# Attention scores from high and low parts of q and k, with the output products in slots 2, 3, 6 and 7

## The chip, the cores and the metric

One core of a Trainium2 chip runs the whole program in one launch. The metric is device time in microseconds (us). The core's engines are named as the profile names them: PE (TensorE, the matrix engine; PEld are its weight loads), DVE (VectorE), ACT (ScalarE), POOL (GpSimd), and SP (SyncE), which issues most transfers. They run side by side and wait for each other on semaphores.

## What is computed

Two decoder blocks in float32 over four sequences of 512 rows and 512 features, 16 heads of 32 features each:

```python
# block 0
ln_out = layernorm(x);  q, k, v = split(ln_out @ w_qkv + b_qkv)
x = x + merge(attention(q, k, v, ltor_mask)) @ w_ao + b_ao
ln_out = layernorm(x);  q = ln_out @ w_q + b_q;  k, v = split(encoder @ w_kv + b_kv)
x = x + merge(attention(q, k, v, cross_mask)) @ w_co + b_co
x = x + gelu(layernorm(x) @ w1 + b1) @ w2 + b2
# block 1: the same cross attention (with a mask over keys) and MLP, own weights
# attention: scores = einsum('bhqd,bhkd->bhqk', q, k) / sqrt(32), masked; softmax; @ v
```

## The kernel before

**Units.** The work is cut into units of one sequence: units 0 to 3 are the self attention of block 0, 4 to 7 its cross attention, 8 to 15 its MLP in two halves, 16 to 19 the attention of block 1 (kind "keys"), 20 to 27 its MLP. Attention units run in two chains, 0 to 7 and 16 to 19; units 0 and 16 open a chain, 7 and 19 end one. Units 0 to 7 have a full mask ("masked" units below), units 16 to 19 only a vector over the keys. There are 12 attention units.

**Slots.** An attention unit has 16 slots. Slot s handles one quad: four heads (group j = s // 4) times one block of 128 query rows. On every engine a slot is written out by hand in `attention_slot`, so the order of the program is the order of the work. PE in slot s: `scores` (L846 to L858) of this quad; `values` (L860) of the quad two slots back; then four times `item_turn` (L830, four 128x128 transposes of one head's probabilities of the quad before) followed by a quarter of a linear job (`linear`, L879); then transposes of reciprocals (slots 0, 4, 8, 12) and of input tiles. `scores` multiplies 32 rows (one head) of float32 q and k; the four heads of a quad stand in four groups of 32 rows and write four banks of PSUM.

**Linear jobs.** `jobs_in(u, s)` says which job a slot has: q or k of head group j, v of a row tile, or o, the output product of the unit before. Each is 12 matmuls of 128x512: all linear products split both factors into a high part of type fp32r and a low part (x minus high, fp32r again), and `three` (L731) adds high*high, high*low and low*high. Slots 0 to 3 hold q1, k1, q2, k2; slots 4 to 7 the four o jobs; 8 and 9 k3, q3; 10 to 15 v0, v1, v2, k0, q0, v3 of the next unit. Nearly every job uses PSUM bank 7, so a job waits in `bank_clear` until the one before it has been read out.

**The other engines in a slot.** ACT (L1237 on): evict the job of the slot before (`evict`, L1166, which writes q or k as float32 with bias, L1181), `exponent` of items 2 and 3 of the quad before, copy the transposed probabilities of its items 0 and 1 to `pT` (`copy_item`, L1189), exponent 0 of this quad, copy 2, exponent 1, copy 3, then reciprocals (L1205) and input tiles (L1160, L1164). DVE (L1051 on): `add_residual` (L989) for an o job of the slot before, `mask_scores` (L999: scale and mask of all four heads out of PSUM, in masked units only), then per head the sum with the additive mask and the row minimum (L1021; L1015 straight from PSUM in "keys" units). Between these stand `tile_low` (L973), `normalise` (L1035, slots 1, 5, 9, 13), `context_low` (L1041) and the layer norm statistics. PE must find the four copies of a quad done before its `values`. The o jobs wait in `out_part` for `ctx_lo`, all four `context_low` of the unit; the last of them stands in slot 2 of the next unit, its `context_high` (L1213) on ACT at slot 2 too.

**What the change touches.** `OUT_AT` (L32), `jobs_in` (L59), `Plan`, the buffers q32 and k32 (whole float32 q and k, all four head groups), `bank_clear`, `scores`, the DVE's `attention_slot` and `mlp_unit`, ACT's `evict` (L1166) and `attention_slot`, and the opening of both chains.

Of the kernel before, what the change touches and what calls it, by code (L numbers as in the profile page):

```python
# [4 lines left out]
P = 128  # L5
# [3 lines left out]
KT = D // P  # L9
# [21 lines left out]
TURN_AT = 3  # L31
OUT_AT = 4  # L32
CTX_AT = 8
# [25 lines left out]
def jobs_in(u, s):  # L59

    opens = u in OPENS
    if s < 4:
        if opens:
            return [[("v", u, 0), ("v", u, 1)], [("v", u, 2), ("v", u, 3)], [("q", u, 1)], [("k", u, 1)]][s]
        return [[("q", u, 1)], [("k", u, 1)], [("q", u, 2)], [("k", u, 2)]][s]
    if s < 8:
        if opens:
            return [[("q", u, 2)], [("k", u, 2)], [], []][s - 4]
        return [("o", u - 1, s - OUT_AT)]
    if s < 10:  # L70
        return [[("k", u, 3)], [("q", u, 3)]][s - 8]
    if u in ENDS:
        return []
    n = u + 1
    return [[("v", n, 0)], [("v", n, 1)], [("v", n, 2)], [("k", n, 0)], [("q", n, 0)], [("v", n, 3)]][s - 10]

# [44 lines left out]
class Plan:  # L121


    def __init__(self):
        self.t_no, self.a_no, self.d_no = {}, {}, {}
        self.x_no, self.ln_no = {}, {}
# [12 lines left out]
        def job(key, bank):  # L139
            numbers = self.d_no if key[0] in "od" else self.a_no  # L140
            numbers[key] = len(numbers)
            self.before[key] = on[bank]
            self.bank_of[key] = bank
            on[bank] = key
# [16 lines left out]
        for chain in CHAINS:  # L161
            job(("q", chain[0], 0), 0)
            job(("k", chain[0], 0), 1)
            for u in chain:
                for s in range(QUADS):
                    quad = QUADS * body_of(u) + s
                    opening = u in OPENS and s == 0
                    if not opening:
                        entry(("p", G * (quad - 1)))
                        entry(("p", G * (quad - 1) + 1))  # L170
                    amid, ends = tiles_in(u, s)
                    if amid:
                        tile(amid)
                    if not opening:
                        entry(("p", G * (quad - 1) + 2))
                        entry(("p", G * (quad - 1) + 3))
# [51 lines left out]
def xattn_program(nc, ins, out):  # L228
# [3 lines left out]
    plan = Plan()  # L232
    t_no, a_no, d_no, x_no, ln_no = plan.t_no, plan.a_no, plan.d_no, plan.x_no, plan.ln_no
    piece_no, low_no, pieces = plan.piece_no, plan.low_no, plan.pieces
# [48 lines left out]
    with ctx:  # L283
        def sb(name, shape, dt=f32):
            return nc.alloc_sbuf_tensor(name, shape, dt)

        def sem(name):
            return ctx.enter_context(nc.semaphore(name))

        arena = (nc.sbuf_base + 31) // 32 * 32  # L290
        q32 = sb("q32", [P, NG, S])
        k32 = sb("k32", [P, NG, S])
        mask = sb("mask", [P, TT, S])
# [55 lines left out]
        d_done = sem("d_done")  # L349
        d_free = sem("d_free")  # L350
        s_done = sem("s_done")
        s_free = sem("s_free")
# [83 lines left out]
        def _(sp):  # L436
# [43 lines left out]
            def attention_slot(u, s):  # L480
# [14 lines left out]
                if kind == "mlp":  # L495
                    if 4 <= s < 8:
                        load_tile(("l", n, s - 4))
                    if 12 <= s < 14:
                        load_tile(("l", n + 1, 2 * s - 24))
                        load_tile(("l", n + 1, 2 * s - 23))  # L500
                if u not in OPENS and OUT_AT < s <= OUT_AT + TT:
                    store("o", u - 1, s - OUT_AT - 1)
                if s == 10:
# [224 lines left out]
        def _(pe):  # L728
# [7 lines left out]
            def bank_clear(key):  # L736
                before = plan.before[key]
                if before is None:
                    return
                if before[0] in "od":  # L740
                    pe.wait_ge(d_free, d_no[before] + 1)
                else:
                    pe.wait_ge(a_free, a_no[before] + 1)
# [102 lines left out]
            def scores(u, s):  # L846
                j, qt = divmod(s, TT)
                quad = QUADS * body_of(u) + s
                if qt == 0:
                    pe.wait_ge(a_free, max(a_no["q", u, j], a_no["k", u, j]) + 1)  # L850
                if quad:
                    if KINDS[u // B] == "keys":
                        pe.wait_ge(rowmin_done, G * quad)
                    else:
                        pe.wait_ge(s_free, quad)
                for g in range(G):
                    h = slice(HD * g, HD * (g + 1))
                    mm(bank(SCORE + g), q32[h, j, qt * P:(qt + 1) * P], k32[h, j, :], start=True, stop=True)\  # L858
                        .then_inc(s_done, 1)

# [88 lines left out]
            for chain in CHAINS:  # L949
                for kt in range(KT):  # L950
                    qk_part(("q", chain[0], 0), kt)
                for kt in range(KT):
                    qk_part(("k", chain[0], 0), kt)
                for u in chain:
# [7 lines left out]
        def _(dve):  # L962
# [82 lines left out]
            def hidden_low(u, m):  # L1045
# [3 lines left out]
                    .then_inc(h_lo, 1)  # L1049

            def attention_slot(u, s):  # L1051
                opens = u in OPENS
                base = NG * body_of(u)
                amid, ends = tiles_in(u, s - 1) if s else (None, [])
                if amid:
                    tile_low(amid)
                if not opens and OUT_AT < s <= OUT_AT + TT:
                    add_residual(("o", u - 1, s - OUT_AT - 1))
                if KINDS[u // B] != "keys":
# [4 lines left out]
                for tile in ends:  # L1064
                    tile_low(tile)
                if s == 2 and not opens:
                    context_low(base - 1)
                if s in (10, 14):
# [34 lines left out]
            def mlp_unit(u):  # L1103
# [14 lines left out]
                for t in range(TT):  # L1118
                    add_residual(("d", u, t))
                    if u == 4 * B - 1 and t < 2:  # L1120
                        tile_low(("e", n, 2 * t))
                        tile_low(("e", n, 2 * t + 1))
                if u == 4 * B - 1:
                    for piece in slot_pieces(4, 2):
                        weight_low(piece)

            for t in range(TT):
# [16 lines left out]
            weight_low((0, 1, 2))  # L1144
            weight_low((0, 1, 3))
            for chain in CHAINS:
                for u in chain:
# [7 lines left out]
        def _(act):  # L1155
# [12 lines left out]
            def evict(key):  # L1168
# [4 lines left out]
                if what == "v":  # L1173
# [3 lines left out]
                    return  # L1177
                if u not in OPENS:
                    act.wait_ge(s_done, G * (QUADS * (body - 1) + TT * (i + 1)))
                name, c = biases[u // B][0 if what == "q" else 1]  # L1180
                nc.scalar.activation((q32 if what == "q" else k32)[:, i, :], src, ACT.Identity, bias=vec(name, c + i))\  # L1181
                    .then_inc(a_free, 1)

# [55 lines left out]
            def attention_slot(u, s):  # L1239
# [10 lines left out]
                if s == CTX_AT:  # L1250
                    context_high(base)
                if s % TT == 2 and s != 6 and not (u in OPENS and s == 2):
                    context_high(base + s // TT - 1)
# [15 lines left out]
                for tile in ends:  # L1269
                    stage(tile)  # L1270

            def turn_over(u):
# [24 lines left out]
            def mlp_unit(u):  # L1297
# [17 lines left out]
                if u == 4 * B - 1:  # L1315
# [15 lines left out]
                    weight_high((4, 2, 3))  # L1331
                    evict(("k", n, 0))
                else:
                    for piece in late:
# [26 lines left out]
            opening_high(10)  # L1361
            opening_high(11)
            for chain in CHAINS:
                for u in chain:
# [32 lines left out]
```

## Time and profile before

| | us |
|---|---|
| median of 3 runs (2242.87 to 2246.73) | 2243.06 |
| the profiled execution, its own time | 2244.65 |
| its span | 2242.9 |
| PE busy | 2124.6 (95%) |
| ACT busy | 1489.4 (66%) |
| DVE busy | 1308.6 (58%) |
| POOL busy | 765.0 (34%) |

The span runs from the first to the last instruction of the profile; its own time is 1.75 us more. Busy shares are means over stages with different limits; the timeline view shows single instructions with start, duration, engine and line, and in brackets the idle time of the engine before one, with what ended it. Where several alike stand in a row ("x4"), the duration is that of the stretch. Durations of neighbours overlap a little, so the distance of two starts is what one costs. float32r operands are printed as f32 in some columns. By the starts of the score groups on PE, plain slots last 6.77 us, slot 0 and others with a transposed tile 7.20; in unit 5 slot 2 starts at 642.53, slot 9 at 691.5 (it lasts 8.16), slot 10 at 699.7 (8.82), slot 14 at 732.8 (6.82) and slot 15 at 739.6 (6.94); in unit 0 slots 2 and 3 last 6.77 and 7.88, in unit 16 6.76 and 7.61.

### The profile page before, as it was taken

The page shows a single profiled execution, that of the slowest core. Times are in us where ns is not written, and L with a number is a line of the kernel's source. Part 1 is how long each engine was busy: PE and PEld are TensorE (multiplying, and loading weights), DVE is VectorE, ACT ScalarE, POOL GpSimd, SP SyncE. Part 2 cuts the span into 40 slices and gives each one's busy share as a digit, 9 for nine tenths or more (in the row PEclk, how much of TensorE's full clock was granted, in tenths as well). Part 3 has the DMA queues.
Part 4 walks back from the last instruction along what each step waited for, and adds up shares of the span by engine and source line. Part 5 has one row for each costly group of instructions (what it writes and reads, how often), then busy time and mean ns, then how long its engine had stood idle before and what let it go on. Part 6 is the DMA issues. An engine that isn't in the chain of part 4 may idle for free.

```text
span 2242.9 us, 44136 instructions
## 1 busy us (share of the span) xinstructions
PE 2124.6 (95%) x16897; PEld 1606.8 (72%) x16897; DVE 1308.6 (58%) x2449; ACT 1489.4 (66%) x3396; POOL 765.0 (34%) x713
## 2 busy tenths in 40 slices
PE   5999999989999999889999999999999979999999
PEld 3677777757677776667887877677777758877787
DVE  4888888887888888863343234454545453333331
ACT  4888888888888888872333235888888883235321
POOL 3412122171433224354554234140404154347320
PEclk9999999999999999999999999999999999999999
DMA  5001010021111111303123223010101122223111
GB/s 165 11 1 58 1 61 27 30 75 49 53 58 45 47 48 44 100 29 103 57 92 120 77 94 113 7 53 26 54 20 59 44 86 66 78 92 110 60 52 52
DMA packets 73719, 135.55 MB, mean 60 GB/s; under 512 B 8252, under 2 KB 8872, under 8 KB 73512
## 3 DMA queue, kind: packets, MB, share of 16 engines
q1 hardware_dynamic: 71784, 129.59, 17.5%
q10 hardware_dynamic: 1728, 3.15, 0.4%
q8 instruction: 137, 2.24, 0.4%
q14 instruction: 70, 0.57, 0.1%
HBM read 103.34 MB, written 29.36 MB: 59 GB/s over the span
## 4 chain that ended last, share of the span: by engine, by line
PE 74%; POOL 8%; DVE 8%; ACT 5%; issue 4%; DMA 0%; SPq 0%; ACTq 0%; POOLq 0%; DVEq 0%
PE psum L732 15%; PE psum L733 15%; PE psum L734 15%; PE psum L835 12%; PE psum L858 8%; PE psum L873 6%; POOL xin L599 5%; DVE probs L999 3%; PE psum L827 2%; DVE probs L1021 2%; ACT xin L1164 2%; POOL rstd L597 2%; ACT pT L1189 1%; ACT probs L1195 1%; DVE encT_lo L973 1%
## 5 line engine op out<-in xcount | busy, mean ns | idle before, releaser
L1195 ACT ACTIVATE probs<-probs,rowmin 128x512 f32<-128x512 f32 x768 | 550.9, 722 | 36.5 <-DVE rowmin L1021 33.7
L1189 ACT ACTIVATE pT<-psum 128x512 f32<-128x512 f32 x768 | 449.8, 594 | 133.1 <-PE psum L835 130.0
L835 PE MATMUL psum<-ident,probs 128*128 128x128 f32 x3072 | 471.0, 278 | 20.3 <-ACT pT L1189 16.4
L835 PEld LDWEIGHTS psum<-ident,probs 128*128 128x128 f32 x3072 | 364.4, 142 | 140.5 <-issue 62.4
L1021 DVE CUSTOM_DVE_ANT_0 probs<-probs,maskadd 128x512 f32<-128x512 f32 x512 | 382.4, 789 | 3.3
L999 DVE SCALAR_TENSOR_TENSOR probs<-psum,mask 128x2048 f32<-128x2048 f32 x128 | 293.1, 2290 | 135.1 <-PE psum L858 134.7
L1230 ACT ACTIVATE probs<-psum,vecs 128x512 f32<-128x512 f32 x128 | 88.1, 689 | 422.7 <-PE psum L734 422.7
L873 PEld LDWEIGHTS psum<-pT,v_sb 128*32 128x32 f32 x6144 | 159.8, 111 | 154.9 <-issue 84.9
L1048 DVE TENSOR_TENSOR hT_lo<-probs,hT_hi 128x512 fp32r<-128x512 f32 x128 | 99.4, 785 | 283.7 <-ACT hT_hi L1237 283.7
L599 POOL TENSOR_SCALAR xin<-xin,moments,rstd 128x512 f32<-128x512 f32 x108 | 245.1, 2270 | 11.8
L613 POOL COPY rspread<-rinv 128x512 f32<-128x512 f32 x48 | 40.4, 842 | 607.0 <-DVE rinv L1030 607.0
L989 DVE TENSOR_TENSOR res<-psum,res 128x512 f32<-128x512 f32 x112 | 76.9, 688 | 262.4 <-PE psum L734 262.0
L1015 DVE CUSTOM_DVE_ANT_0 probs<-psum,maskadd 128x512 f32<-128x512 f32 x256 | 163.6, 683 | 109.5 <-PE psum L858 109.5
L858 PE MATMUL psum<-k,q 32*128 32x512 f32 x1536 | 221.4, 646 | 5.8 <-ACT k L1181 3.5
L873 PE MATMUL psum<-pT,v_sb 128*32 128x128 f32 x6144 | 212.4, 280 | 8.4 <-ACT pT L1189 8.0
L732 PE MATMUL psum<-encT_hi,w_hi 128*128 128x512 f32 x448 | 194.0, 433 | 6.1 <-DVE encT_lo L973 6.1
L732 PE MATMUL psum<-w_hi,hT_hi 128*128 128x512 f32 x512 | 199.5, 390 | 0.0
L734 PE MATMUL psum<-w_hi,hT_lo 128*128 128x512 f32 x512 | 199.2, 389 | 0.0
L733 PE MATMUL psum<-w_lo,hT_hi 128*128 128x512 f32 x512 | 199.2, 389 | 0.0
L732 PE MATMUL psum<-yT_hi,w_hi 128*128 128x512 f32 x448 | 195.1, 436 | 0.0
L1164 ACT ACTIVATE xin<-psum,vecs 128x128 f32<-128x128 f32 x448 | 167.7, 459 | 27.4 <-PE psum L827 26.1
L589 POOL TENSOR_TENSOR w_lo<-w_raw,w_hi 128x512 fp32r<-128x512 f32 x84 | 118.0, 1422 | 174.5 <-ACT w_hi L1221 164.0
(78 smaller groups left out, 3715.3 us busy)
## 6 DMA issues: line engine op xcount, KB each, us to landing
resid<-res SPq DMA_DIRECT2D x96, 256.0 KB, 2.0
xin<-resid SPq DMA_DIRECT2D x96, 256.0 KB, 3.4
res<-resid SPq DMA_DIRECT2D x96, 256.0 KB, 3.8
xin<-in_ctx SPq DMA_DIRECT2D x32, 256.0 KB, 4.5
w_raw<-in_L_xattn_w SPq DMA_DIRECT2D x32, 256.0 KB, 3.7
xin<-in_x SPq DMA_DIRECT2D x16, 256.0 KB, 4.8
res<-in_x SPq DMA_DIRECT2D x16, 256.0 KB, 4.3
mask<-in_mask_Bx1xSxS_ff SPq DMA_DIRECT2D x16, 256.0 KB, 2.6
```

Source lines behind the costliest of these rows:

```text
L599: nc.gpsimd.tensor_scalar(xin[:, i, :], xin[:, i, :], moments[:, i, 0:1], rstd[:, i, 1:2], ALU.subtract, ALU.mult).then_inc(ln_norm, 1)
L732: mm(dst, lhs[0], rhs[0], start=first, stop=False)
L733: mm(dst, lhs[0], rhs[1], start=False, stop=False)
L734: return mm(dst, lhs[1], rhs[0], start=False, stop=last)
L835: end = nc.tensor.transpose(dst[:, kt * P:(kt + 1) * P], probs[:, n % PROBS, kt * P:(kt + 1) * P], ident[:, :])
L858: mm(bank(SCORE + g), q32[h, j, qt * P:(qt + 1) * P], k32[h, j, :], start=True, stop=True)\
L873: end = mm(psum[HD * g:HD * (g + 1), AV, qt * P:(qt + 1) * P], v_sb[:, body % 2, kt, c:c + HD], pT[:, g, kt, :], start=kt == 0, stop=kt == ...
L999: nc.vector.scalar_tensor_tensor(out=probs[:, half:half + G, :], in0=psum[:, SCORE:SCORE + G, :], scalar=-SCALE, in1=mask[:, s % TT, :].un ...
L1021: nc.vector.tensor_tensor_reduce(out=probs[:, n % PROBS, :], in0=probs[:, n % PROBS, :], in1=maskadd[:, s % TT, :], scale=1.0, scalar=3.0e ...
L1164: end = nc.scalar.activation(staged(key)[:, ft, :], src[:, ft, :], ACT.Identity, bias=vec(shift, ft), scale=vec(scale, ft))
L1189: nc.scalar.activation(pT[:, n % G, :, :].rearrange("p k q -> p (k q)"), psum[:, TRANS + e % 2, :], ACT.Copy)\
L1195: nc.scalar.activation(probs[:, n % PROBS, :], probs[:, n % PROBS, :], ACT.Exp, bias=rowmin[:, c:c + 1], scale=-1.0, accum_out=rowsum[:, c ...
```

## The change

Scores are made as three fp32r products like the linear jobs: high q * high k, high q * low k, low q * high k, 12 matmuls in a slot in place of four float32 ones. ACT's eviction of q and k writes the high part (fp32r) instead of the whole; a new instruction on DVE, `split_low`, reads the job's PSUM bank again, adds the bias and subtracts the high part. It stands at the start of DVE's slot behind a q or k job (slots 1, 2, 5, 6, 9, 10, 14 and 15), ahead of `mask_scores`. `scores` and the next user of the bank wait for it. The buffers hold two head groups in place of four. The o jobs move from slots 4 to 7 to slots 2, 3, 6 and 7, and q2 and k2 from 2 and 3 to 4 and 5; `context_high` and `context_low` of the last group move ahead (ACT: to the end of slot 1; DVE: ahead of the mask in slot 2), and the other `context_high` keep their slots 10 and 14. In the units that open a chain, q1 and k1 move ahead of slot 0.

```diff
-OUT_AT = 4
+OUT_AT = [2, 3, 6, 7]
...
+    if u in OPENS:
+        own = {0: [("v", u, 0), ("v", u, 1)], 1: [("v", u, 2), ("v", u, 3)]}
+    else:
+        own = {0: [("q", u, 1)], 1: [("k", u, 1)]} | {slot: [("o", u - 1, t)] for t, slot in enumerate(OUT_AT)}
+    own |= {4: [("q", u, 2)], 5: [("k", u, 2)], 8: [("k", u, 3)], 9: [("q", u, 3)]}
     n = u + 1
+    if u not in ENDS:
+        own |= {10: [("v", n, 0)], 11: [("v", n, 1)], 12: [("v", n, 2)], 13: [("k", n, 0)], 14: [("q", n, 0)],
+                15: [("v", n, 3)]}
+    return own.get(s, [])
...
-        q32 = sb("q32", [P, NG, S])
-        k32 = sb("k32", [P, NG, S])
+        qk_hi = [sb("q_hi", [P, 2, S], f32r), sb("k_hi", [P, 2, S], f32r)]
+        qk_lo = [sb("q_lo", [P, 2, S], f32r), sb("k_lo", [P, 2, S], f32r)]
...
-                if u not in OPENS and OUT_AT < s <= OUT_AT + TT:
-                    store("o", u - 1, s - OUT_AT - 1)
+                if u not in OPENS and s - 1 in OUT_AT:
+                    store("o", u - 1, OUT_AT.index(s - 1))
...
                     pe.wait_ge(d_free, d_no[before] + 1)
+                elif before[0] in "qk":
+                    pe.wait_ge(qk_lo_done, qk_no[before] + 1)
...
-                if qt == 0:
-                    pe.wait_ge(a_free, max(a_no["q", u, j], a_no["k", u, j]) + 1)
+                if u in OPENS and s == 0:
+                    pe.wait_ge(qk_lo_done, qk_no["k", u, 0] + 1)
+                elif qt == 0:
+                    pe.wait_ge(qk_lo_done, max(qk_no["q", u, j], qk_no["k", u, j]) + 1)
...
-                for g in range(G):
-                    h = slice(HD * g, HD * (g + 1))
-                    mm(bank(SCORE + g), q32[h, j, qt * P:(qt + 1) * P], k32[h, j, :], start=True, stop=True)\
-                        .then_inc(s_done, 1)
+                ts = slice(qt * P, (qt + 1) * P)
+                for i, (q_part, k_part) in enumerate(((qk_hi[0], qk_hi[1]), (qk_hi[0], qk_lo[1]), (qk_lo[0], qk_hi[1]))):
+                    for g in range(G):
+                        h = slice(HD * g, HD * (g + 1))
+                        end = mm(bank(SCORE + g), q_part[h, j % 2, ts], k_part[h, j % 2, :], start=i == 0, stop=i == 2)
+                        if i == 2:
+                            end.then_inc(s_done, 1)
...
-                for kt in range(KT):
-                    qk_part(("k", chain[0], 0), kt)
+                pe.wait_ge(vec_done, 1)
+                for key in (("k", chain[0], 0), ("q", chain[0], 1), ("k", chain[0], 1)):
+                    for kt in range(KT):
+                        qk_part(key, kt)
...
+            def split_low(key):
+                what, u, j = key
+                which = 0 if what == "q" else 1
+                name, c = biases[u // B][which]
+                dve.wait_ge(a_free, a_no[key] + 1)
+                nc.vector.scalar_tensor_tensor(out=qk_lo[which][:, j % 2, :], in0=bank(plan.bank_of[key]),
+                                               scalar=vec(name, c + j), in1=qk_hi[which][:, j % 2, :].bitcast(f32),
+                                               op0=ALU.add, op1=ALU.subtract).then_inc(qk_lo_done, 1)
...
-                if not opens and OUT_AT < s <= OUT_AT + TT:
-                    add_residual(("o", u - 1, s - OUT_AT - 1))
+                if not opens and s - 1 in OUT_AT:
+                    add_residual(("o", u - 1, OUT_AT.index(s - 1)))
+                for key in jobs_in(u, s - 1) if s else [] if opens else jobs_in(u - 1, QUADS - 1):
+                    if key[0] in "qk":
+                        split_low(key)
+                if s == 2 and not opens:
+                    context_low(base - 1)
                 if KINDS[u // B] != "keys":
                     mask_scores(u, s)
...
-                if s == 2 and not opens:
-                    context_low(base - 1)
...
                 if u == 4 * B - 1:
+                    split_low(("q", n, 0))
                     for piece in slot_pieces(4, 2):
                         weight_low(piece)
+                    split_low(("k", n, 0))
+                    split_low(("q", n, 1))
+                    split_low(("k", n, 1))
...
+            for what, j in (("q", 0), ("k", 0), ("q", 1), ("k", 1)):
+                split_low((what, 0, j))
...
-                if u not in OPENS:
-                    act.wait_ge(s_done, G * (QUADS * (body - 1) + TT * (i + 1)))
-                name, c = biases[u // B][0 if what == "q" else 1]
-                nc.scalar.activation((q32 if what == "q" else k32)[:, i, :], src, ACT.Identity, bias=vec(name, c + i))\
-                    .then_inc(a_free, 1)
+                if i >= 2:
+                    act.wait_ge(s_done, G * (QUADS * body + TT * (i - 1)))
+                elif body:
+                    act.wait_ge(s_done, G * (QUADS * (body - 1) + TT * (i + 3)))
+                which = 0 if what == "q" else 1
+                name, c = biases[u // B][which]
+                nc.scalar.activation(qk_hi[which][:, i % 2, :], src, ACT.Identity, bias=vec(name, c + i)).then_inc(a_free, 1)
...
-                if s % TT == 2 and s != 6 and not (u in OPENS and s == 2):
+                if s in (10, 14):
                     context_high(base + s // TT - 1)
...
+                if s == 1 and u not in OPENS:
+                    context_high(base - 1)
...
+            evict(("q", 0, 1))
+            evict(("k", 0, 1))
```

## Rows read from the trace of the kernel before

**Rows 1.** Windows, units 1, 5, 17: us, busy PE, PEld, DVE, ACT, POOL, clock, DMA.
```profile
156.63:270.37 113.74, 112.19 (x1121) 81.67 (x1120) 94.69 (x172) 97.24 (x229) 24.09 (x24) 1.00 0.08 29
628.24:746.56 118.32, 114.90 (x1138) 83.22 (x1137) 101.03 (x180) 100.97 (x238) 37.51 (x34) 1.00 0.16 51
1502.18:1617.84 115.66, 113.94 (x1138) 83.38 (x1137) 58.93 (x160) 98.50 (x233) 27.59 (x29) 1.00 0.12 38
```

**Rows 2.** Timeline of PE, slot 3 of unit 5: start us, us, engine, line.
```profile
649.29 1.14 PE L858 MATMUL psum<-k,q 32*128 32x512 f32 x8
650.36 1.08 PE L873 MATMUL psum<-pT,v_sb 128*32 128x128 f32 x32
651.38 0.66 PE L835 MATMUL psum<-ident,probs 128*128 128x128 f32 x4
651.79 0.48 PE L732 MATMUL psum<-encT_hi,w_hi 128*128 128x512 f32 x1
652.10 0.39 PE L733 MATMUL psum<-encT_lo,w_hi 128*128 128x512 f32 x1
652.33 0.39 PE L734 MATMUL psum<-encT_hi,w_lo 128*128 128x512 f32 x1
...
656.06 0.71 PE L858 MATMUL psum<-k,q 32*128 32x512 f32 x4
```

**Rows 3.** Groups by line: DVE shapes, count, busy us, mean ns, idle before.
```profile
L1041 DVE SCALAR_TENSOR_TENSOR ctxT_lo<-ctx,vecs,ctxT_hi 128x512 fp32r<-128x512 f32 x48 | 40.5, 844 | 9.3 <-ACT ctxT_hi L1213 9.3
L989 DVE TENSOR_TENSOR res<-psum,res 128x512 f32<-128x512 f32 x112 | 76.9, 688 | 262.4 <-PE psum L734 262.0
```

**Rows 4.** Timeline of ACT, slot 3 of unit 5.
```profile
649.40 0.69 ACT L1181 ACTIVATE q<-psum,vecs 128x512 f32<-128x512 f32 x1
...
653.69 0.72 ACT L1195 ACTIVATE probs<-probs,rowmin 128x512 f32<-128x512 f32 x1
...
655.58 0.59 ACT L1189 ACTIVATE pT<-psum 128x512 f32<-128x512 f32 x1
656.17 0.69 ACT L1181 ACTIVATE k<-psum,vecs 128x512 f32<-128x512 f32 x1
```

**Rows 5.** Timeline of DVE, slot 3 of unit 5.
```profile
650.58 2.29 DVE L999 SCALAR_TENSOR_TENSOR probs<-psum,mask 128x2048 f32<-128x2048 f32 x1 [1.24 <-PE psum L858]
652.90 0.69 DVE L1021 CUSTOM_DVE_ANT_0 probs<-probs,maskadd 128x512 f32<-128x512 f32 x1
...
655.36 0.08 DVE L1021 DVE_READ_ACCUMULATOR2_ANT rowmin<- 128x1 f32 x1
```

**Rows 6.** Timeline of ACT, unit 5: last context_high, in slot 2 (start 642.53).
```profile
645.31 0.72 ACT L1213 ACTIVATE ctxT_hi<-ctx,vecs 128x512 fp32r<-128x512 f32 x1
```

**Rows 7.** Timeline, unit 5, slot 9 and the start of 10.
```profile
692.12 0.68 ACT L1181 ACTIVATE k<-psum,vecs 128x512 f32<-128x512 f32 x1
...
692.81 2.29 DVE L999 SCALAR_TENSOR_TENSOR probs<-psum,mask 128x2048 f32<-128x2048 f32 x1 [1.27 <-PE psum L858]
...
697.68 0.73 ACT L1195 ACTIVATE probs<-probs,rowmin 128x512 f32<-128x512 f32 x1 [0.46 <-DVE rowmin L1021]
...
699.12 0.63 PE L827 MATMUL psum<-ident,xin 128*128 128x128 f32 x4 [0.33 <-ACT pT L1189]
```

**Rows 8.** Timeline, unit 5, slot 14 and the start of 15.
```profile
733.64 0.71 ACT L1181 ACTIVATE k<-psum,vecs 128x512 f32<-128x512 f32 x1
...
739.52 0.72 ACT L1195 ACTIVATE probs<-probs,rowmin 128x512 f32<-128x512 f32 x1 [0.97 <-DVE rowmin L1021]
```

**Rows 9.** Timeline of PE: the openings, first slots of units 0 and 16.
```profile
38.10 1.14 PE L858 MATMUL psum<-k,q 32*128 32x512 f32 x8 [0.78 <-ACT k L1181]
...
41.19 0.74 PE L732 MATMUL psum<-w_hi,encT_hi 128*128 128x512 f32 x1 [1.95 <-POOL w_lo L589]
...
71.62 1.14 PE L858 MATMUL psum<-k,q 32*128 32x512 f32 x8 [1.05 <-ACT k L1181]
...
1387.50 1.14 PE L858 MATMUL psum<-k,q 32*128 32x512 f32 x8 [0.91 <-ACT k L1181]
```

More of the change, by code:

```diff
@@ L59, in jobs_in @@
 def jobs_in(u, s):
[L61 to L73, printed above, removed]
+    if u in OPENS:
[3 more added lines that the diff above has]
+    own |= {4: [("q", u, 2)], 5: [("k", u, 2)], 8: [("k", u, 3)], 9: [("q", u, 3)]}
     n = u + 1
-    return [[("v", n, 0)], [("v", n, 1)], [("v", n, 2)], [("k", n, 0)], [("q", n, 0)], [("v", n, 3)]][s - 10]
+    if u not in ENDS:
+        own |= {10: [("v", n, 0)], 11: [("v", n, 1)], 12: [("v", n, 2)], 13: [("k", n, 0)], 14: [("q", n, 0)],
+                15: [("v", n, 3)]}
+    return own.get(s, [])
 def tiles_in(u, s):
@@ L124, in __init__ @@
     def __init__(self):
-        self.t_no, self.a_no, self.d_no = {}, {}, {}
+        self.t_no, self.a_no, self.d_no, self.qk_no = {}, {}, {}, {}
         self.x_no, self.ln_no = {}, {}
@@ L141, in job @@
             numbers[key] = len(numbers)
+            if key[0] in "qk":
+                self.qk_no[key] = len(self.qk_no)
             self.before[key] = on[bank]
@@ L163, in __init__ @@
             job(("k", chain[0], 0), 1)
+            job(("q", chain[0], 1), 7)
+            job(("k", chain[0], 1), 6)
             for u in chain:
@@ L232, in xattn_program @@
     plan = Plan()
-    t_no, a_no, d_no, x_no, ln_no = plan.t_no, plan.a_no, plan.d_no, plan.x_no, plan.ln_no
+    t_no, a_no, d_no, x_no, ln_no, qk_no = plan.t_no, plan.a_no, plan.d_no, plan.x_no, plan.ln_no, plan.qk_no
     piece_no, low_no, pieces = plan.piece_no, plan.low_no, plan.pieces
@@ L350, in xattn_program @@
         d_free = sem("d_free")
+        qk_lo_done = sem("qk_lo_done")
         s_done = sem("s_done")
@@ L1056, in attention_slot @@
                     tile_low(amid)
-                if not opens and OUT_AT < s <= OUT_AT + TT:
-                    add_residual(("o", u - 1, s - OUT_AT - 1))
+                if not opens and s - 1 in OUT_AT:
+                    add_residual(("o", u - 1, OUT_AT.index(s - 1)))
+                for key in jobs_in(u, s - 1) if s else [] if opens else jobs_in(u - 1, QUADS - 1):
+                    if key[0] in "qk":
+                        split_low(key)
+                if s == 2 and not opens:
+                    context_low(base - 1)
                 if KINDS[u // B] != "keys":
@@ L1332, in mlp_unit @@
                     evict(("k", n, 0))
+                    evict(("q", n, 1))
+                    evict(("k", n, 1))
                 else:
```

## The prediction, made before the changed kernel had run

> **What bounds the kernel now.** I read the windows of single units first, then the timelines of PE, ACT and DVE in one plain slot, then the same in the slots that last longer. In unit 1 PE is busy 112.19 of 113.74 us, in unit 17 113.94 of 115.66 [rows 1]: PE bounds the attention. The third of the busy columns is DVE: 94.69 us of 113.74 in unit 1, 101.03 of 118.32 in unit 5, and 58.93 of 115.66 in unit 17, where scores need no mask. ACT has 97.24, 100.97 and 98.50. So in masked units three engines are nearly full, and what counts is the order in which they hand over, not the shares.
>
> A plain slot lasts 6.77 us (649.29 to 656.06) [rows 2]: scores 1.07, values 1.02, the rest 4.68 for four transposed items and twelve fp32r matmuls. The eight score records are two waves of four that run side by side: the first wave lasts 0.71, both 1.14, so a wave adds 0.43, and 1.07 minus two waves leaves 0.21 of entry.
>
> The handover inside a masked slot: mask_scores starts 1.29 us after the slot (650.58), the first row minimum at 652.90 is done some 0.7 later, and exponent 0 starts at 653.69 [rows 4, 5]. From there ACT runs without a gap: copy 2, exponent 1, copy 3 (655.58, done 656.17), then at once the eviction of the next slot. PE's values of the next slot need copy 3. They start 1.07 after that slot, so ACT has about 0.9 us to spare, and no more.
>
> **PE's gain.** Three waves of one-pass products replace two waves of 0.43. A dense fp32r matmul of 512 columns costs 0.23 (652.10 to 652.33) [rows 2]: 0.21 + 3 x 0.23 = 0.90, a gain of 0.17 a slot. If a one-pass wave is half of a float32 wave, 0.215, the slot's scores take 0.855 and the gain is 0.215. The trace shows no fp32r product on 32 rows, so these are the near bounds; I take 0.19. In 192 slots (12 units of 16): **-36.5 us**, ends -33 and -41, if PE bounds every slot. The far bound is that the groups of 32 rows do not run side by side for fp32r (a rival).
>
> **What is added.** 96 split_low on DVE (q and k, four groups, 12 units). The nearest rows are context_low, the same operation without PSUM, 844 ns mean with its stretched ones, and add_residual out of PSUM, 688 ns [rows 3]; ends 0.60 and 0.84, I take 0.70, by the PSUM row. In a masked unit that is 8 x 0.7 = 5.6 us on DVE, from 94.69 to some 100 of a unit that would last 110.7: it still fits on average. ACT's evictions stay 96 of 0.69 (to 0.72 if the fp32r write costs what context_high costs [rows 6]): nothing, ACT waits for PE in each slot anyway.
>
> The order costs more than the work. In eight slots of a unit mask_scores now also waits for eviction and split_low. In a plain slot the eviction starts 0.11 after the slot's start (649.29, 649.40) [rows 2, 4]; it is done at 0.75, split_low at 1.5, against 1.29 for the mask before. That is 0.2 later, the 0.9 of slack takes it: cost 0. The second slot of a pair starts its eviction some 0.4 later, because copy 3 is later by 0.2 and PE's slot is shorter by 0.19: mask at 1.9, copy 3 at the very end of the slack. I give the pairs (0.2 us in each of 7 masked units that open no chain) **+1.5**.
>
> *Slot 2.* The first o job now stands here, and its first matmul is due at scores 0.88 + values 1.02 + one item 0.4 = 2.3 us. It needs context_low of the last group. ACT's context_high has gone to the end of slot 1, 0.62 us between copy 3 and the eviction of k1: copy 3 done at 0.4 of the slot, context_high 1.05, eviction 1.65, split_low 2.4, context_low 3.1. PE stands 0.9 us in 7 masked units (6.3) and, with copy 3 earlier by 0.35, 0.55 in three "keys" units (1.7): **+8**. The o job was covered by two slots before (context_high at 645.31, o at slot 4) [rows 6].
>
> *Slots 9 and 10 before a cross unit.* Units 3 to 6 also turn encoder tiles here, and the slot already ends by the chain: exponent 1 waits 0.46 for a row minimum (697.68), and the second tile's transposes wait 0.33 for ACT's copy (699.12) [rows 7]. The eviction of k3 starts only at 692.12, split_low would end about 693.45, and the mask starts then in place of 692.81: 0.65 later, handed to PE whole, and the 0.19 is not gained: 0.85 x 2 slots x 4 units = 6.8. Units 0 to 2 have one input tile here and some slack; I give 0.5 x 2 x 3 = 3. Sum **+9.8**.
>
> *Slots 14 and 15* of the same four units: DVE is late already, exponent 1 waits 0.97 (739.52), and the eviction of k0 starts at 733.64 in a slot that starts at 732.8 [rows 8]. The mask moves from 734.09 to about 735.0, copy 3 ends some 1.2 us after values could start, and slot 15 is late again. Part is caught up in slots 0 and 1; 1.15 a unit remains: **+4.6**.
>
> *Slot 13* before cross and "keys" units (7 of them) ends by POOL's tile, and some others by tile chains: 0.19 in ten slots is not gained, **+2**.
>
> *Moved jobs.* q1 and k1 of units 0 and 16 stand ahead of slot 0: 24 matmuls of 0.23, +5.5 each. They cover the waits 0.78, 1.95 and 0.91 [rows 9], and slots 2 and 3 lose their jobs: from 6.77 and 7.88 in unit 0 (the second with a wait of 1.05 for an eviction [rows 9]) to about 5.6, ACT's four exponents, four copies and a weight. 5.5 - 2.7 - 3.4 = -0.6 in the first chain; 5.5 - 0.9 - 3.8 = +0.8 in the second: **0**. DVE's split_low of k0 stands behind four weight pieces in unit 15; PE works on q1 and k1 meanwhile. SP's four stores stand in slots 3, 4, 7, 8 in place of 5 to 8 and wait for add_residual at the start of these slots; the tile loads behind them have four slots to spare: 0. POOL's orders do not change. The bank: an o or q job now waits for split_low (1.5 to 2.1) and is due at 2.3: 0, save in slot 2, counted above.
>
> **The sum:** -36.5 + 1.5 + 8 + 9.8 + 4.6 + 2 + 0 = -10.6. The profiled execution took 2244.65 us (span 2242.9), so 2234.0; the median of the runs is 2243.06, 1.6 lower, so **2232.5 us**. Its own range is 2222 to 2243, by the bounds of the gain (-41, -33) and about a third of the 26 us of stalls. No difference can be told from none within about 0.2%, 4.5 us.
>
> **Rivals.**
> (a) *The stalls are absorbed.* For it: most slots are plain, and in "keys" units ACT and DVE have slack. Against: waits at 697.68 and 739.52. Only slot 2 costs: -36.5 + 8, or nothing at all, -38: 2205 to 2215, 2210. Chance 0.20.
> (b) *Slower: the loop over DVE and ACT becomes the bound of masked units.* Eviction 0.59, split 0.70, mask 2.32, row minimum 0.70, exponent 0.71, copy 0.48, exponent 0.70, copy 0.59 make 6.79, with handovers near 7.0, against a PE slot of 6.58 [rows 2, 4, 5]. It decides once copy 3 ends over 0.9 us into the next slot. If the mask's delay of 0.66 reaches PE in all 8 such slots of 8 masked units, that is 42, plus slot 2's 8: +13.5, 2257. Against: the pairs are followed by slots that recover. Chance 0.17.
> (c) *Issue paces the products.* 32 value records take 1.02, 0.032 each [rows 2]. If four more records cost that each in series, 0.13 a slot, the gain falls to 0.06: -11.5 + 26 = +14, 2258. Against: twelve records of 0.032 fit in 0.69. Chance 0.07. The Trainium skill, "TensorEngine Tiling (Array Packing)", section "Instruction Overhead", puts some 60 cycles on each matmul; taken as serial, 25 ns at 2.4 GHz by an estimate from that page, four more would take 0.1 of each slot's gain. The value records at 0.032 with 128 columns neither exceed it nor rule it out.
> (d) *fp32r products on 32 rows do not run side by side:* 12 x 0.23 + 0.21 = 2.97, +1.9 in 192 slots: 2608. Against: float32 ones do. Chance 0.03.
> That the change does not do what it says I hold for covered by (d).
>
> **The numbers.** Forecast 0.53, (a) 0.20, (b) 0.17, (c) 0.07, (d) 0.03. Faster by over 0.2% (below 2238.6): 0.42 of the forecast and (a), 0.62. Slower (above 2247.5): 0.14 of (b), 0.05 of (c) and (d), 0.22. Within: the rest of the forecast, (b) and (c), 0.11 + 0.03 + 0.02 = 0.16. The range 2208 to 2257 leaves out (d), half of (c) and the ends of (a) and (b).
>
> **What would show it.** The score group of a plain slot lasts 0.85 to 0.90 and plain slots of "keys" units 6.58: step one. PE's first o matmul in slot 2 waits for ctxT_lo about 0.9 (0.55 in "keys"): step two. Slot 9 of unit 5 grows from 8.16 to about 8.8, slot 10 likewise. Units 17 and 18 shorten by about 2.4, units 4 to 6 stay within 1 us. Wrong would be: a score group of over 1.0, masked units longer by over 3 us (b), or shorter by over 2 (a).

## The result, and the profile after

The changed kernel took 2257.47 us (median of 5, 2255.47 to 2257.94) beside 2246.69 for the kernel before on the same chip: ratio 1.0051, 95% interval 1.0037 to 1.0065. It is slower by half a per cent. The forecast was 2232.5 and faster; the result lies 0.5 us above the range, where the rival of the loop over DVE and ACT had put it. Of the 25 us between forecast and result, 3.6 are the base: the forecast counted from 2243.06, and the kernel before took 2246.69 beside the change. The change itself was forecast at -10.6 and measured at +10.8.

The windows of the same three units come first (window, its length, then busy time of PE, PEld, DVE, ACT and POOL, clock, DMA share, GB/s).

```profile
156.71:273.27 116.56, 110.97 (x1185) 84.60 (x1185) 99.98 (x181) 96.92 (x229) 25.64 (x24) 1.00 0.08 29
639.97:762.34 122.37, 114.30 (x1203) 87.23 (x1202) 104.66 (x185) 100.43 (x236) 36.98 (x34) 0.99 0.15 47
1520.10:1634.26 114.16, 111.83 (x1201) 86.34 (x1201) 64.26 (x168) 98.18 (x233) 27.09 (x29) 1.00 0.12 39
```

Against [rows 1], unit 1 is longer by 2.8 us and unit 5 by 4.05, though PE is busy for less; unit 17, without a mask, is shorter by 1.5. So the scores did become cheaper, and the masked units lost more than that in waits; 1.4 of unit 5's loss is a stretch of lower clock, shown below. The score group of a plain slot on the timeline of PE (unit 5, slot 3) shows the gain:

```profile
662.07 0.51 PE L864 MATMUL psum<-k_hi,q_hi 32*128 32x512 f32 x4
662.41 0.40 PE L864 MATMUL psum<-k_lo,q_hi 32*128 32x512 f32 x4
662.64 0.41 PE L864 MATMUL psum<-k_hi,q_lo 32*128 32x512 f32 x4
```

Three waves of four, the second 0.34 after the first and the third 0.23 later. Here the values still waited a little; where they don't, as in the next slot, they start 0.91 after the first wave. That was 1.07 before [rows 2]. The plain slot lasts 6.60 in place of 6.77: 0.17, the lower of the two near bounds, the one from a dense fp32r matmul.

What came in its place, in slot 2 of unit 1 (timeline of ACT, DVE and PE; the slot starts at 170.40):

```profile
170.78 0.58 ACT L1218 ACTIVATE pT<-psum 128x512 f32<-128x512 f32 x1
...
171.25 0.71 ACT L1242 ACTIVATE ctxT_hi<-ctx,vecs 128x512 fp32r<-128x512 f32 x1
171.87 0.67 ACT L1211 ACTIVATE k_hi<-psum,vecs 128x512 fp32r<-128x512 f32 x1
172.57 0.75 DVE L1065 SCALAR_TENSOR_TENSOR k_lo<-psum,vecs,k_hi 128x512 fp32r<-128x512 f32 x1 [1.33 <-ACT k_hi L1211]
173.24 0.74 DVE L1050 SCALAR_TENSOR_TENSOR ctxT_lo<-ctx,vecs,ctxT_hi 128x512 fp32r<-128x512 f32 x1
...
173.90 2.28 DVE L1008 SCALAR_TENSOR_TENSOR probs<-psum,mask 128x2048 f32<-128x2048 f32 x1
...
174.13 0.47 PE L732 MATMUL psum<-w_hi,ctxT_hi 128*128 128x512 f32 x1 [0.96 <-DVE ctxT_lo L1050]
```

This is the chain of the prediction: copy 3, context_high, eviction, split_low, context_low, then PE's first output product. PE stood 0.96 at that point by the profile. Counted by starts, the output product came 3.73 us into the slot; in the run without split_low (below) it came at 2.32. The mask started 3.5 us into the slot, where 1.29 is usual [rows 5]. Slots 9 to 11 of the same unit show a second form. Here the eviction stands behind ACT's staging of a tile (1.50), and PE waits for bank 7, not for the mask alone:

```profile
222.86 1.50 ACT L1191 ACTIVATE xin<-psum,vecs 128x128 f32<-128x128 f32 x4 [0.32 <-PE psum L829]
...
224.25 0.70 ACT L1211 ACTIVATE k_hi<-psum,vecs 128x512 fp32r<-128x512 f32 x1
...
224.98 0.75 DVE L1065 SCALAR_TENSOR_TENSOR k_lo<-psum,vecs,k_hi 128x512 fp32r<-128x512 f32 x1 [3.03 <-ACT k_hi L1211]
...
225.78 0.50 PE L732 MATMUL psum<-yT_hi,w_hi 128*128 128x512 f32 x1 [0.45 <-DVE k_lo L1065]
...
228.70 0.73 ACT L1224 ACTIVATE probs<-probs,rowmin 128x512 f32<-128x512 f32 x1 [0.88 <-DVE rowmin L1030]
...
234.62 0.50 PE L732 MATMUL psum<-w_hi,encT_hi 128*128 128x512 f32 x1 [0.99 <-DVE q_lo L1065]
...
240.76 1.08 PE L880 MATMUL psum<-pT,v_sb 128*32 128x128 f32 x32 [0.86 <-ACT pT L1218]
```

DVE stood idle 3.03 us before the split, for an eviction whose job had ended before PE turned to that tile, and which ACT took up at 224.25 only; PE then waited 0.45 and, a slot later, 0.99 for the bank, and in slot 11, which has no split at all, 0.86 for the late copy of the quad before.

Units 5 and 6 also lost in slot 11, and that is no wait. The windows of slot 11 in unit 4, which lost nothing there, and in unit 5:

```profile
599.73:606.76 7.03, 7.03 (x78) 5.55 (x78) 5.91 (x11) 6.29 (x15) 3.92 (x5) 1.00 0.21 77
722.13:730.68 8.55, 8.55 (x77) 6.47 (x76) 6.83 (x14) 6.97 (x17) 3.92 (x5) 0.80 0.14 50
```

PE is busy all the time in both, but in unit 5 the granted clock is 0.80 in the mean: part of the slot ran at 1.2 GHz in place of 2.4, and the values (start 723.50) took 1.94 us in place of 1.08. Unit 6 is like unit 5 (8.62, clock 0.80). Slot 10 before it was the same in units 4 and 5 (9.51 us, PE busy 7.66 and 7.67), so what made the clock fall in one of them is not shown. Over the whole profiled execution the mean clock is 0.990, against 0.993 before and 0.992 without split_low; as an estimate from these means, at most 7 us of the difference to the kernel before, and 5 of that to the run without split_low, can be clock.

In the groups by line (count, busy us, mean ns, idle time before), the added instruction looks like this:

```profile
L1065 DVE SCALAR_TENSOR_TENSOR q_lo<-psum,vecs,q_hi 128x512 fp32r<-128x512 f32 x48 | 36.0, 750 | 89.5 <-ACT q_hi L1211 89.5
L1065 DVE SCALAR_TENSOR_TENSOR k_lo<-psum,vecs,k_hi 128x512 fp32r<-128x512 f32 x48 | 36.0, 750 | 69.0 <-ACT k_hi L1211 69.0
L1211 ACT ACTIVATE k_hi<-psum,vecs 128x512 fp32r<-128x512 f32 x48 | 32.9, 685 | 5.4 <-PE psum L734 5.4
```

That is 72 us of split_low (750 ns each, between the ends 600 and 840), and 158.5 us in which DVE stood before one. Not all of this idle time is new: before, DVE stood as well ahead of the mask, 1.24 us in [rows 5], for the scores. The eviction to fp32r costs what the float32 one did.

### The profile page after: what moved, and what is told of

Read it like the earlier page. It is cut to its first block, busy times and chain, and to the rows that moved or that the text cites. A ratio compares the mean times of both kernels' runs of the same rounds, so it can differ in the third digit from the quotient of the medians.

```text
span 2256.0 us, 45781 instructions
## 1 busy us (share of the span) xinstructions
PE 2105.1 (93%) x17665; PEld 1647.1 (73%) x17665; DVE 1363.9 (60%) x2545; ACT 1487.5 (66%) x3396; POOL 763.0 (34%) x713
## 4 chain that ended last, share of the span: by engine, by line
PE 64%; DVE 11%; ACT 9%; POOL 8%; issue 7%; DMA 0%; ACTq 0%; SPq 0%; POOLq 0%; DVEq 0%
PE psum L732 14%; PE psum L734 14%; PE psum L733 14%; PE psum L837 10%; PE psum L880 6%; POOL xin L599 5%; DVE probs L1008 5%; PE psum L864 4%; ACT probs L1224 3%; ACT pT L1218 3%; PE psum L829 2%; DVE probs L1030 2%; ACT xin L1191 2%; POOL rstd L597 2%; DVE ctxT_lo L1050 1%
## 5 line engine op out<-in xcount | busy, mean ns | idle before, releaser
L1030 DVE CUSTOM_DVE_ANT_0 probs<-probs,maskadd 128x512 f32<-128x512 f32 x512 | 372.4, 771 | 3.3
L734 PE MATMUL psum<-encT_hi,w_lo 128*128 128x512 f32 x448 | 176.7, 394 | 0.0
```

What stands on the lines that cost most here:

```text
L734: return mm(dst, lhs[1], rhs[0], start=False, stop=last)
L1030: nc.vector.tensor_tensor_reduce(out=probs[:, n % PROBS, :], in0=probs[:, n % PROBS, :], in1=maskadd[:, s % TT, :], scale=1.0, scalar=3.0e ...
```

## The experiments

Each ran beside the kernel before on the same chip; times are medians. The first three take one part of the change alone.

**Scores alone.** In the kernel before, q32 and k32 become fp32r and the scores three products of them; the low parts are left out, so are their cost and their share of the result.

```diff
-                    mm(bank(SCORE + g), q32[h, j, qt * P:(qt + 1) * P], k32[h, j, :], start=True, stop=True)\
-                        .then_inc(s_done, 1)
+                for i in range(3):
+                    for g in range(G):
+                        h = slice(HD * g, HD * (g + 1))
+                        end = mm(bank(SCORE + g), q32[h, j, qt * P:(qt + 1) * P], k32[h, j, :], start=i == 0, stop=i == 2)
```

> The kernel before with its own order of jobs, its q and k rounded to fp32r by ScalarE and the scores as three one-pass products of these high parts alone (the low parts are left out, so nothing is added on VectorE and nothing waits for it). Theory A (TensorE gained 0.17 us a slot, as the changed trace shows, and what was lost came from the waits of the low parts): 192 slots x 0.17 = 33 us less where TensorE bounds the slot, some 20 slots that end by a tile's chain give nothing; 2212 to 2220 us. Rival B (the three waves cost more than the trace shows, by switches of the array between kinds of products): 2235 to 2250. Rival C (the moved output products are the loss) also says 2212 to 2220 here.

Measured 2221.97 beside 2246.35, ratio 0.9894 (0.9878 to 0.9910): 24 us less. That is 2 us above theory A's window and far from B. Plain slots gave 0.17 each, and most slots that end by a tile's chain gave nothing: by the starts of the score groups all attention slots together gave 19.4 of the 33. The other 5 us lie outside the attention units, where the edit changes nothing; the interval is 3.6 either way.

**Order alone.** The kernel before with the change's `OUT_AT`, `jobs_in`, openings and places of the last context_high and context_low; float32 scores, no low parts.

> The kernel before with the change's order alone: output products in slots 2, 3, 6, 7, q2 and k2 in 4 and 5, the last context_high at the end of slot 1 and context_low ahead of the mask, q1 and k1 ahead of both chains; float32 scores, no low parts. Theory A: without split_low between eviction and context_low, context_low ends about 1.8 us into slot 2, before the first output product is due at 2.5; no stall: 2240 to 2248, as before. Rival C (slot 2 is too early for an output product in any case): a stall of about 1 us in ten units and more in the slots behind, 2253 to 2262.

Measured 2241.49, ratio 0.9987 (0.9976 to 0.9998): 5 us less. Slot 2 lasted 6.76 to 6.77, as before; C falls. Of the gain 2.7 lies in the first opening: unit 1's scores start at 153.94 in place of 156.63. The second gave 3.9 in unit 16 and took 4.5 ahead of it (the products of q and k to the first scores last 10.98 in place of 6.52). The rest lies in stretches that the order doesn't touch, and the interval reaches nearly to no gain. The clock is a rival here: the first slot of unit 0 ran at a granted clock of 0.83 in the kernel before and at 1.00 in this run, and the mean of a whole run was 0.993 in the middle of the runs with the new order, 0.991 in the middle of those of the kernel before. By an estimate from these means that is up to 4.5 us. So the order's own gain may be near nothing.

**split_low alone.** Its instruction, its place and its waits in the kernel before; the scores stay float32 and nothing reads what it writes. As in the change, the first scores of units 0 and 16 wait for it too.

```diff
+                nc.vector.scalar_tensor_tensor(out=qk_lo[:, :], in0=bank(plan.bank_of[key]), scalar=vec(name, c + j),
+                                               in1=whole, op0=ALU.add, op1=ALU.subtract).then_inc(qk_lo_done, 1)
```

> The kernel before with split_low alone: the same instruction behind each q and k job at the same place in VectorE's order, its result written to a buffer that nothing reads; the next user of the bank and the scores of the group wait for it as in the change; float32 scores, the old order of jobs (splits in slots 1 to 4, 9, 10, 14, 15). Theory A: the low parts cost what the change lost: four slots in a row with a split in place of two pairs, 0.7 us in each of slots 9 to 11 and 1 to 2 in 14 and 15 of the masked units, little in the units with a key mask: 25 to 40 us more, 2268 to 2285. Rival D (only VectorE's busy time counts: 96 x 0.6 us, and it has room on average): 2243 to 2250.

Measured 2273.44, ratio 1.0122 (1.0105 to 1.0139): 27 us more. D falls. But the places were partly others than I had said: four splits in a row in slots 1 to 4 cost only 4 us over all 12 units, slots 9 to 11 cost 12 and slot 15 cost 6 (sums of the slots' lengths against the kernel before). Of these 6, slot 15 of unit 4 has 3.6, at a granted clock of 0.84; in units 5 and 6 it grew by 1.1 at 1.00.

The three parts add up to -24 - 5 + 27 = -2, the change measured +11. The next run says what the rest is.

**The change without split_low.** All three products read the high parts; the low parts are left out, and nothing waits for them.

```diff
-                for i, (q_part, k_part) in enumerate(((qk_hi[0], qk_hi[1]), (qk_hi[0], qk_lo[1]), (qk_lo[0], qk_hi[1]))):
+                for i, (q_part, k_part) in enumerate(((qk_hi[0], qk_hi[1]), (qk_hi[0], qk_hi[1]), (qk_hi[0], qk_hi[1]))):
...
             def split_low(key):
...
-                nc.vector.scalar_tensor_tensor(out=qk_lo[which][:, j % 2, :], in0=bank(plan.bank_of[key]),
...
+                return
```

> The changed kernel without split_low: the low parts of q and k are left out (all three score products read the high parts), so VectorE has nothing added and neither the mask nor bank 7 waits for it; order of jobs, buffers and openings as changed. Theory A (the low parts' wait is all that turned the gain into a loss): the parts measured alone add up, 24 less for the scores and 5 less for the order: 2212 to 2222 us. Rival C (the early output products lose together with the shorter slots): 2228 or more.

Measured 2221.18 beside 2245.36, ratio 0.9897 (0.9883 to 0.9912). So everything lost, some 35 us (10.8 + 24.2), hangs on split_low. Slot by slot against this run, the changed kernel is longer by 11.3 us in slot 2 (all units together), 17.2 in slots 9 to 11, 5.3 in slot 15 and 3.8 in slots 6 and 7. Of the 17.2, slot 11 of units 5 and 6 has 3.1, by the lower clock shown above. Units 16 to 19 are longer by 0.2 in all, but only because unit 19 of this run lost 2.6 in slots 12 to 14, at a clock of 0.85 against 0.96; units 17 and 18 are longer by 0.8 each.

The missing 13 us have two parts. Split_low costs 35 here and 27 alone, 8 more: slot 2, which cost nothing with the order alone and next to nothing with split_low alone, has 11 more by the two together (the chain shown above), slots 9 to 11 have 5 more, and others have less. The other 5 are that the scores' gain and the order's don't add (24 + 5 against 24). That is no more than the three intervals allow, and it is left open.

**split_low behind the mask.** Same work, same engine, the instruction one place later.

```diff
-                for key in jobs_in(u, s - 1) if s else [] if opens else jobs_in(u - 1, QUADS - 1):
-                    if key[0] in "qk":
-                        split_low(key)
...
                 if KINDS[u // B] != "keys":
                     mask_scores(u, s)
+                for key in jobs_in(u, s - 1) if s else [] if opens else jobs_in(u - 1, QUADS - 1):
+                    if key[0] in "qk":
+                        split_low(key)
```

> The changed kernel with split_low behind mask_scores instead of ahead of it (same work, same engine). The mask is not held up, but bank 7 is read out 2.3 us later. If the delay of the mask is what costs (A1): 2235 to 2248. If the bank is (A2): the next job's first product, due at 2.3 us of the slot, waits until about 4.2 in eight slots of a masked unit, over 1.5 us each: 64 x 1.7 = 110 more in masked units, 2330 to 2380; the units with a key mask, where no mask stands there, stay as changed.

Measured 2320.83, ratio 1.0345 (1.0328 to 1.0363), 63 us more than the change. A1 falls; it is A2's mechanism, at little more than half of its price. Some 6 of the 63 us are slot 2 of units 2, 3, 5 and 7, which lasted 10.3 at a lower clock where units 1, 4 and 6 took 8.7. On the timeline of unit 5's slot that starts at 687.79 the split now ends after the mask, and PE stands before the next job:

```profile
688.88 2.29 DVE L1008 SCALAR_TENSOR_TENSOR probs<-psum,mask 128x2048 f32<-128x2048 f32 x1 [1.35 <-PE psum L864]
691.09 0.74 DVE L1065 SCALAR_TENSOR_TENSOR q_lo<-psum,vecs,q_hi 128x512 fp32r<-128x512 f32 x1
...
691.89 0.50 PE L732 MATMUL psum<-encT_hi,w_hi 128*128 128x512 f32 x1 [1.53 <-DVE q_lo L1065]
```

So neither of the two places tried on DVE is a good one in a masked slot: ahead of the mask it delays the chain of exponents, behind it the bank. A place between the row minima was not tried.

**The eviction first.** The change, with one move on ACT.

```diff
-                    for key in jobs_in(u, s - 1) if s else jobs_in(u - 1, QUADS - 1):
-                        if key[0] != "o":
-                            evict(key)
                     exponent(G * quad - 2)
...
+                for key in jobs_in(u, s):
+                    if key[0] != "o":
+                        evict(key)
                 for tile in ends:
                     stage(tile)
```

> The changed kernel with one move on ScalarE: the eviction of a slot's q, k or v job stands at the end of that slot, ahead of the staging of tiles and of context_high, in place of the start of the next slot behind them. VectorE's work is the same. Theory A (the stall is the queue: tile staging of 0.6 to 1.5 us or context_high of 0.6, then eviction, then split_low, then mask and bank 7): slot 2 shrinks by about 0.6, slots 9 to 11 by 0.6 each in seven masked units; 2236 to 2246. Rival D (VectorE's added work itself makes the masked units longer, wherever the eviction stands): 2253 to 2258.

Measured 2244.63, ratio 0.9991 (0.9980 to 1.0001), 13 us less than the change with the same work on every engine. D falls again. Slot 2 of unit 1 went from 8.00 to 7.38, slots 9 to 11 from 7.94, 8.22, 7.53 to 7.17, 7.11, 6.59. But in units 4 to 6 slots 12 and 13 grew by 9 us together (about 1 of it in slot 13 of unit 6, at a lower clock). The likely reason is that v's eviction now stood ahead of a tile that POOL waits for. Hence:

**The eviction first, in slots 0 to 9 alone.**

```diff
+                for key in jobs_in(u, s) if s < 10 else []:
```

> The changed kernel with the eviction at the end of its slot, ahead of tiles and context_high, for slots 0 to 9 alone; the v jobs and k0, q0 (slots 10 to 15) are evicted as in the change. The kernel with all evictions moved gained 13 us, but its slots 12 and 13 grew by 1.6 and 1.3 us in units 4 to 6. Theory A: that was the v eviction ahead of the tile that GpSimd waits for; with it put back these four units give back 8 to 10: 2234 to 2238 us. Otherwise 2243 to 2248.

Measured 2238.00, ratio 0.9972 (0.9962 to 0.9982): 6.6 us less again, at the upper end of what was expected; slots 12 and 13 of units 4 to 6 came back to 1 us above those of the change. Slot 15 of unit 4 lasted 10.42 (8.84 in the change), but at a granted clock of 0.84, where the same slot of units 5 and 6 kept 8.04 at 1.00. The growth of 1.6 is what the lower clock cost in slot 11 above, so it need not be the order.

**The split on POOL.** ACT evicts q and k whole into one raw buffer, which frees bank 7 at once; POOL makes both parts. The four jobs ahead of each chain keep the way of the change.

```diff
+                nc.scalar.activation(qk_raw[:, :], src, ACT.Identity, bias=vec(name, c + i)).then_inc(a_free, 1)
...
+                nc.gpsimd.tensor_copy(qk_hi[which][:, i % 2, :], qk_raw[:, :]).then_inc(qk_hi_done, 1)
+                nc.gpsimd.tensor_tensor(qk_lo[which][:, i % 2, :], qk_raw[:, :], qk_hi[which][:, i % 2, :].bitcast(f32),
+                                        ALU.subtract).then_inc(qk_lo_done, 1)
```

> The changed kernel, but ScalarE evicts q and k whole (float32) into one raw buffer, which frees bank 7, and GpSimd makes the high part (a copy, 0.7 us) and the low part (a subtraction, 1.4 us) from it; only the four jobs ahead of each chain keep the old way. VectorE has its old work. Full result. Theory A: the stalls at the mask and at bank 7 go: near the kernel without low parts, 2216 to 2226 us. Rival E (GpSimd's 2.1 us in eight slots collides with its tile work in slots 9 and 10 and stretches VectorE's row minima, 0.69 to 1.09 us where both run): 2235 to 2255.

Measured 2234.63, ratio 0.9954 (0.9939 to 0.9969): between A and E, nearer E. Slots 0 to 9 of units 1, 2 and 4 to 6 are no longer than those of the run without split_low. What stays is slots 10 and 11 before a cross unit (10.08 and 8.55 in unit 5, 8.64 and 7.03 without split_low). Slot 11 of unit 5 ran at a granted clock of 0.80 with PE busy throughout, so its 1.5 us are the clock; slot 10 ran at 1.00. In slot 10 POOL works on from the tile's normalisation into the split, 4.4 us from 698.92 to 703.35, and DVE's instructions beside it take long (timeline, unit 5):

```profile
698.92 2.09 POOL L605 TENSOR_SCALAR xin<-xin,moments,rstd 128x512 f32<-128x512 f32 x1
...
700.97 0.69 POOL L655 CAST q_hi<-qk_raw 128x512 fp32r<-128x512 f32 x1
...
701.75 1.60 POOL L657 TENSOR_TENSOR q_lo<-qk_raw,q_hi 128x512 fp32r<-128x512 f32 x1
...
702.13 1.77 DVE L1074 SCALAR_TENSOR_TENSOR ctxT_lo<-ctx,vecs,ctxT_hi 128x512 fp32r<-128x512 f32 x1
...
704.54 0.72 ACT L1250 ACTIVATE probs<-probs,rowmin 128x512 f32<-128x512 f32 x1 [2.57 <-DVE rowmin L1054]
```

context_low, 0.75 where POOL did not run beside it, took 1.77 beside q_lo, and exponent 1 waited 2.57 for its row minimum.

**Both.** k3 and q3 (slots 8 and 9) are split by DVE with the eviction at the end of their own slot, all others in the chains by POOL. Against the version before this one, the choice is:

```diff
 def direct(key):
-    return key[1] in OPENS and key[2] < 2
+    return key[2] == 3 or key[1] in OPENS and key[2] < 2
```

> The two better versions joined: the jobs of head group 3 (k3, q3, slots 8 and 9, where GpSimd has tiles to work on) take the way of the change, split by VectorE out of bank 7, with the eviction ahead of the tiles; all others go through the raw buffer and GpSimd. Full result. By the slots of the two traces: 8.64 + 7.04 in slots 10 and 11 of units 4 to 6 in place of 10.1 to 10.5 + 8.0 to 8.6, about 3 us each, and some 2 in unit 3, against the version on GpSimd alone (2234.6): 2220 to 2227. If the two ways wait for each other (their low parts count on one semaphore) the time stays at 2232 to 2240.

Measured 2223.07 beside 2247.44, ratio 0.9897 (0.9883 to 0.9912), inside what was expected: 1.0% faster than the kernel before, with the low parts computed, and at the same ratio as the change without them. The page of this kernel, busy time by engine:

```profile
span 2221.3 us, 45940 instructions
## 1 busy us (share of the span) xinstructions
PE 2096.9 (94%) x17665; PEld 1644.3 (74%) x17665; DVE 1343.8 (60%) x2481; ACT 1484.6 (67%) x3396; POOL 892.6 (40%) x841
```

POOL went from 763.0 in the changed kernel to 892.6, DVE from 1363.9 to 1343.8.

## Why the prediction was wrong

Against the kernel beside it the change missed its forecast by 21 us (+10.8 in place of -10.6). Ten of these are a gain that was put too high, eleven are the cost of split_low, put too low (35 in place of 23.9); up to 5 of the 35 may be clock, by the estimate above.

**The gain was mis-sized.** The scores took 0.17 less a slot, the lower near bound; I had taken 0.19, and put 2 us on slots that end by something else. The scores alone gave 24, not 34.5. I checked which slots PE bounds for the added waits, but multiplied the gain by all 192.

**The bank was costed at nothing.** "The bank: an o or q job now waits for split_low (1.5 to 2.1) and is due at 2.3: 0, save in slot 2, counted above" holds in a plain slot only. Where the eviction stands behind a tile's staging of 1.5 us it failed: PE waited 0.45 and 0.99 for bank 7. I had the row of such a late eviction (0.6 after the slot's start [rows 7]) and used it for the mask alone.

**Slots 9 and 10 were right in kind and too few.** In units 4 to 6 they grew by 0.69 each, forecast 0.65. But units 0 to 2 lost about as much each, where I gave 0.5, and slot 11 lost too: 17.2 in slots 9 to 11 against 9.8 for two slots. Slot 11 has no split. In units 0 to 2 it lost 0.9 each for the copies of the quad before, one slot late; in units 5 and 6 it lost 1.5 each at the lower clock, which the prediction had no term for.

**Slot 2** was the predicted chain, but it started later than the prediction had it. Copy 3 was to be done 0.4 us into the slot; it was done at 0.96, and context_low at 3.6 in place of 3.1. PE's wait of 0.96 looks like the predicted 0.9, but counted by starts the output product came 1.4 late: 11.3 in place of 8 over all units. In the units with a key mask it was 0.57 a unit against 0.55. **Slots 14 and 15** cost 5.5 by the run without split_low, against 4.6. **Slots 6 and 7** cost 3.8 over all units, where I gave 1.5 to all pairs.

**The openings** were put at 0 (-0.6 and +0.8; by its own rows the second sum gives +1.4, since slots 2 and 3 of unit 16 could lose 3.2 and not 3.8). The order alone showed -2.7, part of it by the clock, and +0.6.

**The rivals.** The slower one named the loop through eviction, split, mask, exponents and copies, and 2257. The time agrees, and so does the sign named for it: units 4 to 6 are longer by 4.0, 4.05 and 4.15, over 3 (in the last two 1.4 is the clock). Its base was 3.6 lower, though, and the way to its sum holds only in part: it had all eight split slots of a masked unit pay 0.66. Slots 1, 5, 14 and 15 of units 1 and 2 lasted 6.59 to 6.60 with a split: they do not pay. Those pay where ACT has a tile or context_high ahead of the eviction, or where DVE is late already, as in slot 15 of units 4 to 6. That no products were serialised and that issue did not pace them is seen in the waves: twelve records took 0.91, three waves and an entry. By the rule of some 60 cycles of overhead a matmul (the Trainium skill, "TensorEngine Tiling (Array Packing)", section "Instruction Overhead"), if it is taken as serial, an estimate gives 0.1 of each slot's gain lost; the trace does not agree, the slots gained the 0.17 of the dense rows.

## What to carry to other kernels

When a step of an engine's chain is to wait for another engine, look up what stands ahead of the releasing instruction in that engine's queue in each kind of slot, not in the plain one: moving the evictions ahead of staging and context_high gave back 13 us in all at the same work, though in slots 12 and 13 of three units it cost 9. A second reader of a PSUM bank makes the bank's release as late as that reader. A whole copy that frees the bank, with the split done later from SBUF by POOL, kept 11 of the 24 us; with DVE taking the two jobs where POOL is busy it kept all 24. Multiply a gain only by the slots that the engine bounds. And look at the granted clock of a slot before its length is put down to a wait.

## What the runs showed of the hardware

fp32r products on 32 rows ran four side by side: in the group shown the waves start 0.34 and 0.23 us apart, and 0.23 is what a dense one costs. A float32 wave costs 0.43 [rows 2]. Three one-pass products of a quad so cost only 0.17 less than one float32 product. DVE instructions on SBUF operands took 1.70 for two tile_low (1.29 in slot 10 of the changed kernel) and 1.77 for context_low (0.75 alone) while POOL worked on SBUF beside them; that the one stretched the other is read from their overlap, and no run measured it by itself. A slot in which PE was busy throughout lasted 7.03 us at a granted clock of 1.00 and 8.55 at 0.80.
